# Output map in six pieces beside the last attention branch, gate weights laid out ahead, convolution partly in 32x32 blocks

## The diff under test

The output map is made per band of 8 rows and per tile (6 x 3 pieces of 384 columns). Tile 1 (`map_middle`) takes full-height matmuls, and tiles 0 and 2 (`map_sides`) only the 64 rows of `omap` that belong to their images. Bands 0 to 4 of tile 1, and bands 0 to 3 of tiles 0 and 2, are put into the program between the score passes of `br2`, with their copies (`keep_map`) in ScalarE's program; the rest comes after the last band. `x1`, the tile that holds z, gets memory of its own, and the wraps are cut up. The product of the gate's second layer is arranged otherwise: `w2` is spread out by TensorE ahead of the last map pieces, and the hidden vector is then multiplied in on VectorE. The convolution's tiles 1 and 2 go to TensorE in 32x32 blocks, and tile 0 to VectorE.

```diff
+            def map_middle(k, j, bank):
+                if j == 0:
+                    pe.wait_ge(wrap_done, MAPPABLE[k])
+                mm = pe.matmul(ps[:, bank, 0:TOK], w_out_sb[:, j, 1, :], map_rows(omap[j], 0, P, k),
+                               start=(j == 0), stop=(j == 2))
...
+            def map_sides(k, j, bank0, bank2):
+                if j == 0 and k < BANDS - 2:
+                    pe.wait_ge(x1_done, 3 * k + 1)
+                    pe.wait_ge(s.yq_ready, br2.band0 + k + 4 if k + 4 <= BANDS else 2 * BANDS)
+                for t, at, bank in ((0, 0, bank0), (2, 64, bank2)):
+                    mm = pe.matmul(ps[:, bank, 0:TOK], w_out_sb[at:at + 64, j, t, :], map_rows(omap[j], at, 64, k),
+                                   start=(j == 0), stop=(j == 2), skip_group_check=True)
...
                         second_pass(f, k, wp, step)
+                        if f is br2 and step < 3:
+                            if wp == 2 and k >= 1:
+                                map_middle(k - 1, step, DEN_BANK)
+                            if wp == 0 and k >= 2:
+                                map_sides(k - 2, step, DEN_BANK, MISC_A)
...
             rearrange_out(br2, BANDS - 1)
-            pe.wait_ge(wrap_done, 6)
-            for t in range(TILES):
-                for c, (r, count) in enumerate(CHUNKS):
...
-                        mm = pe.matmul(ps[:, i % 2, 0:count * WD], w_out_sb[:, j, t, :],
-                                       omap[j][:, r:r + count, 0:WD], start=(j == 0), stop=(j == 2))
...
+            for t in range(TILES):
+                for a in range(TAPS):
+                    pe.matmul(ps[:, MISC_B, (t * TAPS + a) * RED:(t * TAPS + a + 1) * RED], w2_sb[:, a, t, :], unit[:, :],
+                              start=True, stop=True, skip_group_check=True)
+            for g in range(4):
...
+                mm = pe.matmul(ps[:, MISC_B, at:at + 2], spread[:, g, :, :].rearrange("p q m -> p (q m)"), vec_sb[:, 1, 1:3],
...
+            for j in range(3):
+                map_sides(BANDS - 2, j, S_BANK, S_BANK + 1)
+            for j in range(3):
+                map_middle(BANDS - 1, j, T_BANK)
+            for j in range(3):
+                map_sides(BANDS - 1, j, T_BANK + 1, PV_BANK)
...
-                    mm = pe.matmul(ps[:, 3, t * TAPS + a:t * TAPS + a + 1], w2_sb[:, a, t, :], hid[:, 1:2],
-                                   start=True, stop=True, skip_group_check=True)
+                mm = pe.matmul(ps[:, DEN_BANK, t * RED:(t + 1) * RED], images[:, t * P:(t + 1) * P], hid_row[:, :],
+                               start=True, stop=True, skip_group_check=True)
...
-                    mm = pe.matmul(ps[:, 4 + c % 2, 0:count * WD], diag_w[:, a, :],
-                                   x1[t][:, r + dr:r + dr + count, dc:dc + WD], start=(a == 0), stop=(a == TAPS - 1))
+            for i in range(4):
+                t, d = QUADS[4 * i][0:2]
+                if i >= 2:
+                    pe.wait_ge(conv_step, 4 * (i - 1))
+                for g in range(4):
+                    for a, (dr, dc) in enumerate(TAP_AT):
+                        for q in range(4):
+                            r = (4 * d + q) * CELL_ROWS + dr
+                            pr = slice(32 * g, 32 * g + 32)
+                            mm = pe.matmul(ps[32 * q:32 * q + 32, 4 * (i % 2) + g, 0:CELL], diag_w[pr, t - 1, a, :],
+                                           x1[t][pr, r:r + CELL_ROWS, dc:dc + WD], start=(a == 0), stop=(a == TAPS - 1),
+                                           skip_group_check=True)
+                    mm.then_inc(conv_psum, 1)
...
+            def keep_map(k, t, bank):
+                act.wait_ge(map_done, 3 * k + (2, 1, 3)[t])
...
+                act.activation(dst, src, ACT.Identity, bias=vec_sb[:, 0, t:t + 1],
+                               accum_out=sums[:, t, k:k + 1]).then_inc(x1_done, 1)
...
+                        if f is br2 and wp == 2 and step == 3 and k >= 1:
+                            keep_map(k - 1, 1, DEN_BANK)
+                        if f is br2 and wp == 0 and step in (3, 5) and k >= 2:
+                            keep_map(k - 2, step - 3, *((DEN_BANK,) if step == 3 else (MISC_A,)))
...
+            for i, (t, d, g) in enumerate(QUADS):
+                act.wait_ge(conv_psum, i + 1)
+                act.activation(quads[t - 1][:, d, g, :], ps[:, 4 * (i // 4 % 2) + g, 0:CELL],
+                               ACT.Identity, bias=bias4[:, g, t - 1:t]).then_inc(conv_step, 1)
...
             dve.wait_ge(wt_ready, 1)
-            for a in range(TAPS):
-                dve.tensor_scalar(diag_w[:, a, :], ident, wt[:, TILES - 1, a:a + 1], None, ALU.mult).then_inc(diag_ready, 1)
+            dve.tensor_tensor(diag_w.rearrange("p t a m -> p (t a) m"), cell[:, :].unsqueeze(1).to_broadcast([P, taps, 32]),
+                              wt[:, 1:, :].rearrange("p t a -> p (t a)").unsqueeze(2).to_broadcast([P, taps, 32]), ALU.mult)\
+                .then_inc(diag_ready, 1)
```

More of the change, by code:

```diff
@@ L47 @@
 EPS = 1e-5
-MAPROWS = 10
-CHUNKS = [(r, min(MAPROWS, H - r)) for r in range(0, H, MAPROWS)]
 TILES = B * C // P
-DVE_STORES = [(0, 0, H), (1, 0, H // 2), (1, H // 2, H)]
+SUMMED = [3 * BANDS - 1, 3 * BANDS - 2, 3 * BANDS]
+CELL_ROWS = 6
+CELL = CELL_ROWS * WD
+MAPPABLE = [5 + k for k in range(BANDS - 1)] + [BANDS + 6]
+ROW_STORES = [(0, H // 2), (H // 2, H)]
+QUADS = [(t, d, g) for t in (1, 2) for d in range(2) for g in range(4)]
 TAPS = 4
@@ L405, in _, with store_quarter, store_rows @@
                 over_bands(body)
-            sp.wait_ge(s.pv_done, 4 * MINIS * BANDS)
-            sp.dma_start(w2_sb, w2t).then_inc(w2_in, 16)
[L411 to L415, removed]
+            def store_quarter(i, q):
+                t, d = QUADS[4 * i][0:2]
+                sp.wait_ge(conv_step, 4 * i + 4)
+                src = quads[t - 1][32 * q:32 * q + 32, d, :, :]
+                at = (4 * d + q) * CELL
+                dst = rows[t].rearrange("(g i) n -> i g n", i=32)[:, :, at:at + CELL]
+                sp.dma_start(dst, src).then_inc(stored, 16)
+            def store_rows(i):
+                r0, r1 = ROW_STORES[i]
+                sp.wait_ge(conv_out, i + 1)
+                sp.dma_start(rows[0][:, r0 * WD:r1 * WD], res0[:, r0:r1, :].rearrange("p r c -> p (r c)")).then_inc(stored, 16)
+            sp.wait_ge(s0.proj_done, 2 * BANDS)
+            sp.dma_start(w2_sb, w2t).then_inc(w2_in, 16)
+            for i in range(4):
+                if i == 3:
+                    store_rows(0)
+                for q in range(4 if i < 3 else 2):
+                    store_quarter(i, q)
+            store_rows(1)
+            sp.wait_ge(stored, 16 * (16 + len(ROW_STORES)))
         @block.tensor
@@ L638, in slot @@
                                 pe.wait_ge(s0.diff_done, 4 * (k0 + 1))
+                            if f is br2 and k >= 2:
+                                pe.wait_ge(x1_done, 3 * (k - 1))
                             rearrange_out(fp, kp)
@@ new lines, in _ @@
+            for j in range(3):
+                map_sides(BANDS - 1, j, T_BANK + 1, PV_BANK)
+            pe.wait_ge(pool_step, TILES)
+            for t in range(TILES):
+                mm = pe.matmul(ps[0:96, MISC_A, 0:1], w1_sb[:, t, :], pooled[:, t:t + 1], start=(t == 0), stop=(t == TILES - 1))
+            mm.then_inc(hid_psum, 1)
+            pe.wait_ge(hid_step, 3)
+            for t in range(TILES):
+                mm = pe.matmul(ps[:, DEN_BANK, t * RED:(t + 1) * RED], images[:, t * P:(t + 1) * P], hid_row[:, :],
+                               start=True, stop=True, skip_group_check=True)
@@ new lines, in _ @@
+            mm.then_inc(row_psum, 1)
+            pe.wait_ge(border_done, 3 * TILES)
+            pe.wait_ge(diag_ready, 1)
+            for i in range(4):
+                t, d = QUADS[4 * i][0:2]
+                if i >= 2:
[9 more added lines that the diff above has]
+                    mm.then_inc(conv_psum, 1)
@@ L797, in _ @@
             copy_out(br2, BANDS - 1, MINIS - 1)
[L800 to L817, removed]
+            act.wait_ge(derived_psum, 1)
+            act.activation(derived[:, :], ps[:, MISC_B, 0:TILES * TAPS * RED + 8], ACT.Copy).then_inc(derived_done, 1)
+            keep_map(BANDS - 2, 0, S_BANK)
+            keep_map(BANDS - 2, 2, S_BANK + 1)
+            keep_map(BANDS - 1, 1, T_BANK)
+            keep_map(BANDS - 1, 0, T_BANK + 1)
+            keep_map(BANDS - 1, 2, PV_BANK)
+            for i, (t, d, g) in enumerate(QUADS):
+                act.wait_ge(conv_psum, i + 1)
+                act.activation(quads[t - 1][:, d, g, :], ps[:, 4 * (i // 4 % 2) + g, 0:CELL],
+                               ACT.Identity, bias=bias4[:, g, t - 1:t]).then_inc(conv_step, 1)
+            t, d = QUADS[-1][0:2]
+            act.wait_ge(conv_step, len(QUADS))
+            for q in (2, 3):
+                at = (4 * d + q) * CELL
```

(60 more changed lines are left out.)

99 lines of the change are left out of this document (46 added, 53 removed).

## The program it belongs to

```python
y = einsum('oc,bchw->bohw', w_in, x) + b_in          # 96 channels
y = y * inv + (beta - mean * inv)                    # batch norm, inv from gamma and var
for i, ws in enumerate((2, 4, 8)):                   # three branches, 32 channels each
    t = roll(y_i, (-ws//2, -ws//2))                  # windows of ws x ws, 8 heads, q and v of 2 channels
    attn = softmax(einsum('nhic,nhjc->nhij', q, q))
    outs_i = roll(einsum('nhij,nhjc->nhic', attn, v), (ws//2, ws//2))
z = einsum('oc,bchw->bohw', w_out, concat(outs)) + b_out      # the output map
pooled = z.mean(axis=(2, 3))                                  # the gate, per image
h = relu(batchnorm(pooled @ w1.T))                            # 12 values
wt = h @ w2.T + b2                                            # 9 taps per channel, masked to the first 4
out = depthwise_conv3x3(z, wt) + bias                         # each image has its own weights
```

## Where the time went without the edit

| what | value |
|---|---|
| time, median of 3 | 492.65 us |
| time of the profiled execution | 495.76 us |
| its span | 494.0 us |
| TensorE matmuls busy | 367.0 us (74%) |
| TensorE weight loads busy | 205.4 us (42%) |
| VectorE busy | 310.0 us (63%) |
| ScalarE busy | 218.7 us (44%) |
| GpSimd busy | 128.1 us (26%) |
| chain that ended last, by engine | PE 41%, DVE 34%, issue 9%, ACT 9%, DMA 4% |

### Its profile

How to read it: one execution, slowest core, us unless ns; L and a number is a source line. 1 busy time by engine, 2 the same in 40 slices (tenths; PEclk the granted TensorE clock), 3 DMA queues, 4 the chain that set the end, 5 groups by cost and what they waited for, 6 DMA issues and landing times.

```text
span 494.0 us, 18244 instructions
## 1 busy us (share of the span) xinstructions
PE 367.0 (74%) x8092; PEld 205.4 (42%) x8092; DVE 310.0 (63%) x449; ACT 218.7 (44%) x476; POOL 128.1 (26%) x111
## 2 busy tenths in 40 slices
PE   2046786777867777796876878878788786699895
PEld 0014545455454554442432534334344343244642
DVE  3973357868868689778668566865658661300096
ACT  1105634646446555344544464574654655033111
POOL 7942145452455424644502002020020000000000
PEclk9999989999899999979977999999989999799879
DMA  8373563553734636333134134334342200100006
GB/s 215 119 135 110 119 180 70 112 175 88 188 74 108 183 91 186 69 85 104 37 90 120 47 92 131 70 88 133 92 129 60 50 4 15 39 0 0 1 29 258
DMA packets 88906, 48.08 MB, mean 97 GB/s; under 512 B 66236, under 2 KB 86556, under 8 KB 88700
## 3 DMA queue, kind: packets, MB, share of 16 engines
q1 hardware_dynamic: 88108, 45.74, 35.5%
q10 hardware_dynamic: 720, 1.18, 0.6%
HBM read 28.02 MB, written 17.69 MB: 93 GB/s over the span
## 4 chain that ended last, share of the span: by engine, by line
PE 41%; DVE 34%; issue 9%; ACT 9%; DMA 4%; POOL 1%; SPq 1%; DVEq 0%; ACTq 0%
DVE mx L1004 10%; PE ps L511 10%; PE ps L547 9%; PE ps L659 8%; ACT prob L774 6%; PE ps L568 5%; DMA right<-mt 4%; PE ps L427 3%; DVE omap L1116 3%; DVE rden L1027 3%; DVE rden L985 3%; PE ps L493 2%; DVE hilo L1018 2%; DVE hilo L1016 2%; PE ps L460 2%
## 5 line engine op out<-in xcount | busy, mean ns | idle before, releaser
L1004 DVE TENSOR_REDUCE mx<-ps 128x8 f32<-128x512 f32 (+1 forms) x216 | 140.2, 685 | 106.6 <-PE ps L511 105.6
L511 PE MATMUL ps<-right,left 126*32 126x256 bf16 (+3 forms) x1728 | 146.1, 335 | 54.9 <-ACT prob L774 17.8
L774 ACT ACTIVATE prob<-ps 128x512 f32<-128x512 f32 x216 | 125.0, 596 | 107.3 <-PE ps L511 104.0
L511 PEld LDWEIGHTS ps<-right,left 126*32 126x32 bf16 (+3 forms) x1728 | 55.2, 104 | 127.3 <-ACT prob L774 38.9
L547 PE MATMUL ps<-prob,vmz 128*24 128x32 f32 (+1 forms) x4608 | 71.1, 213 | 18.4 <-ACT prob L774 12.8
L547 PEld LDWEIGHTS ps<-prob,vmz 128*24 128x24 f32 x4608 | 61.0, 106 | 38.2 <-ACT prob L774 17.3
L427 PE MATMUL ps<-xband,w_in_sb 96*32 96x192 f32 (+1 forms) x480 | 35.4, 403 | 14.6 <-DMA bn_sb<-in_bn 7.4
L873 POOL TENSOR_TENSOR parts<-yq,ones 128x384 bf16<-128x384 f32 x12 | 10.1, 839 | 124.3 <-ACT yq L695 117.3
L659 PE MATMUL ps<-omap,w_out_sb 128*128 128x480 f32 (+1 forms) x90 | 38.1, 588 | 4.2 <-DVE omap L1085 4.2
L850 POOL TENSOR_TENSOR e<-yq 128x1536 f32<-128x1536 f32 x6 | 19.7, 3288 | 68.6 <-ACT yq L695 68.6
L1027 DVE RECIPROCAL rden<-ps 128x384 f32<-128x384 f32 x12 | 30.6, 2546 | 10.9 <-PE ps L568 10.9
(11 more groups left out here) (74 smaller groups left out, 353.8 us busy)
## 6 DMA issues: line engine op xcount, KB each, us to landing
xband<-in_xw SPq DMA_DIRECT2D x12, 624.0 KB, 5.2
left<-left_d SPq DMA_DIRECT2D x36, 192.0 KB
right<-right_d SPq DMA_DIRECT2D x288, 24.0 KB
xband<-in_xw SPq DMA_DIRECT2D x6, 702.0 KB, 5.9
left_d<-parts SPq DMA_DIRECT2D x12, 288.0 KB
right_d<-parts SPq DMA_DIRECT2D x12, 288.0 KB
left_d<-parts SPq DMA_DIRECT2D x12, 192.0 KB
right_d<-parts SPq DMA_DIRECT2D x12, 192.0 KB
```

The lines of the kernel that those rows point to most:

```text
L511: mm = pe.matmul(ps[n * w:n * w + n, bank, t * HEADS * n:(t + 1) * HEADS * n], left[wp][0:rows, b, n * w:n * w + n], right_view(f, wp)[0:r ...
L774: act.activation(prob[:, step, :], ps[:, T_BANK + step % 2, :], ACT.Exp).then_inc(s.exp_done, 1)
L1004: dve.tensor_reduce(mx[:, step * BANK // n:(step + 1) * BANK // n], ps[:, S_BANK + step % 2, :].rearrange("p (x n) -> p x n", n=n), AX.X, ...
```

## Measured

Run time went up by 2.7%.

The changed kernel took 506.32 us, the median of four runs (505.71 to 508.85), beside 493.4 us for the kernel before in the same comparison. The ratio is 1.027, with a 95% interval of 1.019 to 1.034: slower by 2.7%, and outside the range of the prediction (477 to 504).

The account below looks back on a forecast made before the run. Behind the last band all was taken as one chain: output map on TensorE, gate, convolution ended by VectorE, stores. Minus 25 (map), minus 4 (gate), plus 14 (convolution), plus 14 (bands) gave minus 1: 492 us, range 477 to 504.

Parts of the forecast that it names:

- no change that matters: Whole kernel, likeliest case: the terms sum to minus 1, giving 492 us; chance 0.36 for within 2%.
- longer convolution: Convolution after the gate: 512 block instructions take 31 to 36 us against VectorE's 19 us before, plus 14 us.
- longer bands: Bands: the map adds about 18 us to TensorE and 13 ScalarE copies; 14 of 28 us lengthen the chain.
- shorter output map behind the bands: Behind the last band: 15 products remain, so the map ends near 438 instead of 463 us, minus 25.
- shorter gate: Gate: it loses the 5.28 us product and gains small ones, minus 4 us.
- the low clock at the map: Map behind the bands: the lower clock adds 3 us to about 6 us for the remaining products.
- The gaps that the forecast counted on: Bands: TensorE waits 0.62 us for a maximum and 0.96 us for an exponential; little added work falls into gaps.
- half-height pairs: Map behind the bands: 15 remaining products take about 6 us if these pairs overlap.
- The spreading of w2: Before the last map pieces: some 7 us at 0.22 us per instruction, 4 of them under division and wraps.
- slow case: Whole kernel: 505 us if band additions are exposed almost whole and blocks reach only 36 us; slower by over 2%: 0.28.
- fast case: Whole kernel: near 475 us if different row groups overlap or bands hide most map work; faster by over 2%: 0.36.

## Afterwards

### Why the prediction was wrong

The forecast was 492 us with no change that matters; 506.3 was measured. The forecast named four terms: a longer convolution, longer bands, a shorter output map behind the bands, and a shorter gate. The first two were too small, and the step that failed is the convolution's: its overlap and its clock were both wrong. A further 6.8 us, ahead of the last branch, were in no term.

**The convolution: plus 14 forecast, plus 18.5 measured, and for reasons other than those given. This is the main cause of the slower kernel.** The prediction held that the 32x32 blocks run four at a time, one for each column group, that the four row groups come one after another and gain nothing, and that all this is at the full clock. At the full clock they run 6.9 at a time, since blocks of the next row group start beside those of the last: with TensorE kept busy through the gate they took 18.85 us, where the forecast had 31 to 36. But in the changed kernel the whole stage ran at a granted clock of 0.50, the 1.2 GHz level, and took 35.13 us. The clock had fallen in the waits of the gate, as in the kernel before. There the convolution's 128x128 matmuls were at 1.00 again after 4 us, and after 6 us in the changed kernel with the old convolution put back; the 32x32 blocks were not in 35 us of unbroken work, in any of the three traces that had them behind the waits of the gate. Two errors, one in each direction, gave a number near the right one, by luck. The runs that prove it: with the old convolution put back alone the kernel took 485.0 us, and with only eight useless products of 128x128 put into the waits ahead of the convolution 487.5 us, against 506.3. Part of these differences lies ahead of the last branch, where nothing was changed. From the last division of the branch to the end it is 58.9 us in the changed kernel, 40.7 with the old convolution and 44.8 with the eight products: 18.2 and 14.1 us for the convolution and its clock. The forecast had counted 3 us for the low clock at the map and nothing at the convolution, although the trace of before showed 0.50 to 0.53 up to the convolution's fourth microsecond.

The Trainium skill, "TensorE: Matmul & The Clock Gate", Part 1, has the engine's clock depend on how busy it has been, 1.2 GHz when idle and 2.4 when busy. By that rule the changed kernel should have risen to the high level early in a stage that is busy from end to end. The kernel before (0.53, then 1.00) and the run whose 32-column blocks were given all 128 rows (0.50, then 1.00) agree; the 32x32 blocks at 0.50 for 35.13 us do not, and here the measurement decides.

On blocks side by side, the Trainium skill, "TensorEngine Tiling (Array Packing)", Key Properties, says that different tiles can execute in parallel. The traces agree: 6.9 at a time with 32 rows, 4.0 with 128 rows. A forecast with this overlap and the full clock would have put the stage near the 18.85 us of the kernel kept busy, and been wrong in the other direction.

**The map in the bands: plus 14 forecast, plus 18.2 measured.** The forecast took half of 28 us of TensorE's and ScalarE's work as exposed. In fact TensorE's share was exposed nearly whole (19.1 us more busy time, 18.2 us longer bands) and ScalarE's hardly. With nearly all of the products left out, and every copy kept, the bands lost 14.3 of the 18.2 us. Each product stands in TensorE's program ahead of the next score pass, for which VectorE waits: its waits for score passes grew from 40.6 to 57.2 us. The gaps that the forecast counted on were smaller than it read them. Its 0.62 and 0.96 us are waits of the weight loads; the matmuls ran on through the first and waited 0.48 us at the second.

**The map behind the bands: minus 25 forecast, minus 29.4 measured** (from the first matmul to the start of its last copy, 38.1 us before and 8.7 after). The half-height pairs overlap as expected. The spreading of w2 was priced at 7 us by the 0.22 us of an instruction at the low clock, 3 of them exposed; it ran at the high one in 3.9 us, hidden under the division and the wraps. The low clock at the map was priced at 3 us and cost 1.7 (3.86 us for the first pair, 2.21 for the last).

**The gate: minus 4 forecast, minus 3.4 measured.** This step was right.

**The sum.** These terms come to plus 3.3 us with the 0.6 us that are saved ahead of the map. The profiled pair differs by 10.1 us, and the remaining 6.8 lie ahead of the first division of the last branch, where the program is the same but for four small copies. In the traces of the changed kernel and its variants this point lies between 282.5 and 289.1 us, with stretches of low clock in other places each time. The granted clock up to there was 0.95 in the kernel before (282.4 us) and 0.92 in the changed one (289.1 us); with the map's products left out of the bands, which changes nothing up to there, it was 0.95 again (282.5 us). The new placement of the tiles is not the cause: alone, in the kernel before, it gave 1.0005 of the time before. So these microseconds go along with the clock; why it was lower there in the changed kernel stays open. On it hangs how much of the 2.7% is the change's own. That the convolution decides the sign does not hang on it: from the first division of the last branch to the end it is 211.6 us before, 215.0 in the changed kernel, and 196.7 with the old convolution.

The forecast had named a slow case, 505 us, if the additions in the bands were exposed almost whole and the blocks reached only 36 us. Both came about by the numbers, but the 35.1 us came from the clock and not from the overlap. It had also named a fast case, 475 us, if blocks of different row groups overlapped; they did, and the kernel was slower all the same.

### What to carry to other kernels

Before work is moved to TensorE behind a stretch of small, waiting steps, read the granted clock at its start, and look in a trace whether matmuls of that shape bring it back: here 32x32 blocks stayed at 1.2 GHz for all of 35 us, and eight dummy products of 128x128 in the waits ahead of them were worth 14 us from the last division to the end. To hide work in a loop, look for an engine whose time nobody waits for in that loop; in bands where TensorE was busy 80% of the time, 19 us of extra matmuls cost 18 us. A gap in the row of weight loads is not yet a gap of the matmuls. Two errors of opposite sign can make a term look right, so price each factor, overlap and clock, from its own rows.

### What the runs showed of the hardware

- Float32 matmuls of 32x32 blocks, 288 columns, in 512 instructions: 18.85 us when they began at a granted clock of 1.00, 35.13 us when they began at 0.50. In neither case did they change the level; the second was so in three traces.
- The same 512 instructions with 128 rows by 32 columns of the array brought the clock from 0.50 to 1.00 (0.89 over the window from 4.6 to 9.6 us after their start), and ran four at a time in place of seven (one trace).
- Instructions of neighbouring row groups overlap when each group is 32 rows high, beyond the order of the program: 12 of the second group started before the last of the first, which was the 44th to start and not the 32nd.
- Eight products of 128x128 by 384 columns whose results nobody reads kept the granted clock at 1.00 through the gate, and shortened what follows the last division from 58.9 to 44.8 us.
- Half-height float32 matmuls on the two halves of the array, 12 instructions of 384 columns, took 2.21 us, as long as 6 of full height (2.20 us).
